# A two-layer convolution block: another order and depth for its last stage, and a different store for its last chunk

**Profile.** One profiled execution on the slowest core, in us unless ns is written; L12 is line 12 of the kernel. 1 busy time (PEld: TensorE's weight loads), 2 busy tenths in 40 slices (PEclk: granted clock), 3 DMA queues, 4 the chain that ended last, 5 costly groups with the idle time before them and its releaser, 6 DMA issues.

```text
span 348.7 us, 3830 instructions; the slowest of 8 cores (340.9 to 348.7 us)
## 1 busy us (share of the span) xinstructions
PE 265.2 (76%) x1214; PEld 136.4 (39%) x1214; DVE 244.9 (70%) x493; ACT 171.7 (49%) x261; POOL 82.4 (24%) x126
## 2 busy tenths in 40 slices
PE   0137159989999799787999998989849479699550
PEld 0137035445555445433455454444414134244210
DVE  3775774588987269458599889898884779696310
ACT  3342552252342426463256574747426968878110
POOL 6675660033303143003223100310210000001030
PEclk9985558999999879989899999999987969969865
DMA  7997220559981345810266556174521646667383
GB/s 226 306 291 221 67 68 0 160 153 237 258 255 58 109 162 177 237 25 21 60 161 179 103 189 110 45 154 149 83 100 10 99 89 99 111 99 110 78 103 62
DMA packets 26511, 45.51 MB, mean 131 GB/s; under 512 B 7092, under 2 KB 21020, under 8 KB 26492
## 3 DMA queue, kind: packets, MB, share of 16 engines
q1 hardware_dynamic: 21500, 33.99, 33.2%
q0 software_dynamic: 4992, 11.30, 20.5%
HBM read 13.43 MB, written 20.17 MB: 96 GB/s over the span
## 4 chain that ended last, share of the span: by engine, by line
PE 34%; DVE 26%; DMA 15%; ACT 9%; SPq 8%; issue 5%; POOL 1%; POOLq 0%; DVEq 0%; ACTq 0%
PE ps_md L1364 17%; DMA edge<-sums 7%; PE ps_nums L1265 6%; DVE sums L1192 5%; DMA stg<-in_xP 5%; SPq L666 5%; DVE sums L1169 4%; PE ps_md L1265 3%; PE ps_nums L1333 3%; DMA xin<-in_xP 2%; DVE ef L1043 2%; SPq L571 2%; ACT x L862 1%; DVE st L1132 1%; ACT sums L885 1%
## 5 line engine op out<-in xcount | busy, mean ns | idle before, releaser
L1364 PE MATMUL ps_md<-hl,w 128*128 128x448 f16 (+1 forms) x378 | 81.2, 360 | 2.7 <-DVE w L1118 2.7
L1364 PE MATMUL ps_md<-sh,w 128*128 128x448 f16 (+3 forms) x294 | 66.8, 369 | 10.9 <-ACT x L862 10.9
L571 POOL DMA_DIRECT2D sh<-hl x84 | 40.4, 489 | 105.8 <-PE ps_md L1364 95.8
L862 ACT ACTIVATE x<-ps_md,yb 128x448 f32<-128x448 f32 x42 | 25.9, 633 | 63.8 <-PE ps_md L1364 38.5
L1364 PEld LDWEIGHTS ps_md<-hl,w 128*128 128x128 f16 x378 | 37.5, 100 | 40.6 <-DVE w L1118 4.0
L1364 PEld LDWEIGHTS ps_md<-sh,w 128*128 128x128 f16 (+1 forms) x294 | 28.6, 100 | 42.2 <-ACT x L862 14.1
L1132 DVE BATCH_NORM_STATS2 st<-x 128x6 f32<-128x464 f32 x42 | 26.3, 638 | 25.7 <-ACT x L862 25.7
L1265 PE MATMUL ps_nums<-sums,cst 128*128 128x448 f32 x60 | 31.9, 637 | 1.0 <-DVE w L1226 1.0
L1265 PE MATMUL ps_md<-sums,cst 128*128 128x448 f32 x60 | 28.2, 568 | 0.0
L1192 DVE TENSOR_TENSOR_SCAN sums<-xq 128x464 f32<-128x464 f32 x24 | 25.2, 1104 | 0.0
L1210 DVE TENSOR_TENSOR edge<-edge 64x928 bf16<-64x928 f32 x10 | 11.9, 1190 | 15.5 <-DMA edge<-sums 15.4
(11 more groups left out here) (185 smaller groups left out, 393.9 us busy)
## 6 DMA issues: line engine op xcount, KB each, us to landing
out_xP<-x SPq DMA_DIRECT2D x14, 703.5 KB, 5.1
xin<-in_xP SPq DMA_DIRECT2D x9, 672.0 KB, 6.6
sh<-hl SPq DMA_DIRECT2D x84, 56.0 KB, 2.4
out_xP<-w POOLq DMA_DIRECT2D x5, 703.5 KB, 7.1
out_xP<-xin POOLq DMA_DIRECT2D x4, 703.5 KB, 7.1
out_xP<-stg POOLq DMA_DIRECT2D x4, 703.5 KB, 6.8
sums<-in_xP SPq DMA_DIRECT2D x4, 672.0 KB, 12.5
hl<-stg SPq DMA_DIRECT2D x3, 672.0 KB, 7.0
```

The costliest lines, as they stand in the source:

```text
L571: eng.dma_start(sh[row:row + EACH, SLOT[c], parts, 2:2 + CPX], hl[place:P:SHIFT_PERIOD, tiles, src_parts, a:a + CPX]).then_inc(ready[SLOT[ ...
L862: nc.scalar.activation(x1_rows(n, c), pixels(ps_m[m % 2][:, a:a + CPX]), ACT.Identity, bias=yb[:, n:n + 1], scale=1.0 / WS).then_inc(s_me, 1)
L1364: last = nc.tensor.matmul(ps_m[m % 2][:, 0:CPX + e], w16[0:k_rows, i, f, wpart, n * P:(n + 1) * P], rhs, start=(t == 0), stop=(t == len(te ...
```

**Old kernel.**

- median of 3 runs: 348.92 us (346.13 to 349.15)
- profiled execution: 350.6 us, span of the core shown 348.7 us
- spans of the 8 cores: 340.9 to 348.7 us
- TensorE, VectorE, ScalarE, GpSimd busy: 265.2, 244.9, 171.7, 82.4 us
- last 14 us (335 to 349): TensorE, VectorE busy: 0.63, 1.69 us

**Task.**

```python
def _L1_conv_ref(x):                      # WINDOW = (1, 5, 20)
    s = box_sum(box_sum(x, 1, w0), 2, w1)
    num = box_sum(s * s, 3, w2)
    d = box_sum(box_sum(box_sum(x * x, 1, w0), 2, w1), 3, w2)
    ...
    denum = d * norm[None, :, :, None]
    return jnp.nan_to_num(num / denum, nan=FILL)
...
x = x + _L0_conv_ref(_gn(x), ...)
x = x + _L1_conv_ref(_gn(x))
return x
```

**Change tried.** The second image's moments and normalisation are put ahead of its last window sums and of the last edge step of the first image. In the last stage, `energy`, `ssq` and `edges` run three chunks ahead of `dens` instead of two, and `fix` and `square` four instead of three. Of the four edge copies of a chunk of the second image, SyncE's queue issues two and GpSimd's two. An eviction of layer 0 waits for the window sum and the squares of its own tile only, and `energy` waits tile by tile. The last chunk of the second image is not stored after layer 0; its ratio is added to it on VectorE, and the sum is stored plainly, tile by tile, by SyncE's queue.

```diff
             f"project:{c + 2}.0 keep:{c + 2}.0 ..."
-            f"project:{c + 2}.2 keep:{c + 2}.2 window:{c + 2}@2 edge:{c + 2}"
+            f"project:{c + 2}.2 keep:{c + 2}.2 " + (f"window:{c + 2}@2 edge:{c + 2}" if c < CHUNKS - 3 else "")
             for c in range(CHUNKS - 2))
 ...
         LEFT = CHUNKS - 2
+        END = CHUNKS - 1
         ROUND_LAST = (
-            f"moments1 tile:{LEFT}.0@1 tile:{LEFT}.1@1 norm1 square:0 tile:{LEFT}.2@1 tile:{LEFT + 1}.0@1 fix:0 fix:1 "
-            f"energy:0 ssq:0 edges:0 square:1 tile:{LEFT + 1}.1@1 tile:{LEFT + 1}.2@1 energy:1 ssq:1 edges:1 square:2 "
-            f"edge:0 fix:2",
-        ) + tuple(f"energy:{c + 2} dens:{c} nums:{c} logs:{c} edge:{c + 1} ssq:{c + 2} edges:{c + 2} ratio:{c} "
-                  f"fix:{c + 3} square:{c + 3}" for c in range(CHUNKS))
+            f"moments1 tile:{LEFT}.0@1 norm1 tile:{LEFT}.1@1 square:0 edge:{END}@1 fix:0 tile:{LEFT}.2@1 energy:0 ssq:0 "
+            f"edges:0 tile:{END}.0@1 square:1 tile:{END}.1@1 fix:1 tile:{END}.2@1 window:{END} ssq:1 edge:0 energy:1 "
+            f"edges:1 square:2 fix:2 energy:2 ssq:2 edges:2 square:3 fix:3",
+        ) + tuple(f"dens:{c} nums:{c} logs:{c} energy:{c + 3} edge:{c + 1} ssq:{c + 3} edges:{c + 3} ratio:{c} "
+                  f"fix:{c + 4} square:{c + 4}" for c in range(CHUNKS))
 ...
+        def copy_edges(eng, i, c, rows, copied):
+
+            done = CHUNKS * (i - 1) + c
+            if i == B:
+                eng.wait_ge(s_zero, 3 + 1 + 2)
+
+            wait(eng, s_el, done - 1)
+            eng.wait_ge(s_sq, done + 1)
+            eng.wait_ge(s_tap, done + 1)
+            for kt, first, count, row in rows:
+                eng.dma_start(buffer(done)[1][row:row + count, :, :],
+                              buffer(done)[0][first:first + count, :, kt, :]).then_inc(copied[done % 2], 16)
 ...
+                    copy_edges(sp, i, c, EDGES if i < B else EDGES[0::2], s_e)
+                elif what == "ratio" and c == CHUNKS - 1:
+
+                    for kt in range(KT):
+                        sp.wait_ge(s_out, kt + 1)
+                        sp.dma_start(out_v[i - 1, c][:, kt, :],
+                                     ratio(CHUNKS * (i - 1) + c)[:, kt, :]).then_inc(s_last, 16)
-                elif what == "keep" and n == KT - 1:
+                elif what == "keep" and n == KT - 1 and (i, c) != (B - 1, CHUNKS - 1):
 ...
+                elif what == "edges" and i == B:
+
+                    copy_edges(pool, i, c, EDGES[1::2], s_ep)
 ...
                         act.wait_ge(s_st[c], 16)
-                        act.wait_ge(s_s[0], KT * (c + 1))
-                        act.wait_ge(s_q, c + 1)
+                    if i:
+                        act.wait_ge(s_s[0], KT * c + n + 1)
+                        act.wait_ge(s_q, KT * c + n + 1)
 ...
+                        if c == CHUNKS - 1:
+                            dve.wait_ge(s_rat, GM + KT * c + n + 1)
+                            nc.vector.tensor_tensor(r, r, x1_rows(n, c), ALU.add).then_inc(s_out, 1)
```

More of the change, by code:

```diff
@@ L493, in build @@
         s_e = [sem(f"edges_copied{b}") for b in range(2)]
+        s_ep = [sem(f"edges_copied_by_pool{b}") for b in range(2)]
         s_el = sem("edges_low_written")
@@ L501, in build @@
         s_acc = [sem(f"ratio_added{b}") for b in range(len(ratios))]
-        s_last = sem("last_ratio_added")
+        s_out = sem("last_out_written")
+        s_last = sem("last_out_stored")
         def wait(eng, s, value):
@@ L676, in _ @@
             for c in range(CHUNKS):
-                sp.wait_ge(s_st[c], 16 * B)
+                sp.wait_ge(s_st[c], 16 * (B if c < CHUNKS - 1 else B - 1))
             for b in range(len(ratios)):
@@ L713, in do @@
                     pool.dma_start(out_v[i - 1, c], ratio(done), accum_op=ALU.add).then_inc(s_acc[done % len(ratios)], 16)
-                elif what == "ratio":
+                elif what == "edges" and i == B:
+                    copy_edges(pool, i, c, EDGES[1::2], s_ep)
+                elif what == "ratio" and c < CHUNKS - 1:
                     done = CHUNKS * (i - 1) + c
                     pool.wait_ge(s_st[c], 16 * i)
[L718 to L725, removed]
+                    pool.wait_ge(s_rat, GM + KT * (c + 1))
+                    pool.dma_start(out_v[i - 1, c], ratio(done), accum_op=ALU.add).then_inc(s_acc[done % len(ratios)], 16)
                 elif what == "read" and i < 0:
@@ L871, in do @@
                     for kt in range(KT):
-                        ins = nc.scalar.activation(rows_of(squares(done)[:, kt, :], LEAD), x1_rows(kt, c), ACT.Square,
-                                                   bias=nb1[:, kt:kt + 1], scale=rs1[:, kt:kt + 1])
-                    ins.then_inc(s_q, 1)
+                        nc.scalar.activation(rows_of(squares(done)[:, kt, :], LEAD), x1_rows(kt, c), ACT.Square,
+                                             bias=nb1[:, kt:kt + 1], scale=rs1[:, kt:kt + 1]).then_inc(s_q, 1)
                 elif what == "ssq":
@@ L1185, in do @@
                     done = CHUNKS * (i - 1) + c
-                    dve.wait_ge(s_q, done + 1)
                     if i == B:
@@ L1191, in do @@
                     for kt in range(KT):
+                        dve.wait_ge(s_q, KT * done + kt + 1)
                         nc.vector.tensor_tensor_scan(buffer(done)[0][:, 1, kt, :], squares(done)[:, kt, LEAD:ROW],
@@ L1207, in do @@
                     done = CHUNKS * (i - 1) + c
-                    dve.wait_ge(s_e[done % 2], 16 * len(EDGES) * (done // 2 + 1))
+                    both = [d for d in range(done % 2, done + 1, 2)]
+                    later = [d for d in both if d >= CHUNKS]
+                    dve.wait_ge(s_e[done % 2], 16 * (len(EDGES) * (len(both) - len(later)) + len(EDGES[0::2]) * len(later)))
+                    wait(dve, s_ep[done % 2], 16 * len(EDGES[1::2]) * len(later))
                     up, down = (buffer(done)[1][a:a + LOWROW, :, :].rearrange("p q n -> p (q n)") for a in (0, LOWROW))
```

**Effect.** The edit saved 5.8% of the run time.

The changed kernel took 328.61 us (median of 4 runs) against 349.03 us for the kernel before: a ratio of 0.9415, with a 95% interval of 0.9369 to 0.9461, or 20.4 us less. The forecast was 334.4 us, with 328 to 342 as its range. One execution of the changed kernel (345.8 us), in which one die ran at a lower clock, is left out of the ratio; the median of the other three is 328.3 us.

The account below looks back on a forecast made before the run. VectorE was taken to set the pace, held in the last stage by late edge copies. Evictions 2 + order 2.1 + copies 10.0 + end 2.3 - additions 1.9 = 14.5 us, so 348.9 - 14.5 = 334.4 us, between 328 and 342.

Parts of the forecast that it names:

- Edge copies a chunk earlier and on two queues: Last stage: VectorE's two waits for edge copies, 10.0 us, should vanish as copies get a whole chunk more; TensorE starves less.
- Moments first: Ahead of the last stage: moments could start about 5.2 us earlier; a 3.14 us window sum returns later, leaving 2.1.
- Evictions per tile: Overlapped stage: VectorE's 0.84 us idle before an evicted tile's statistics, five times 4.2 us, counted as 2, TensorE nearly full.
- The end: Last three stores: plain landing 3.4 us against 5.7 accumulating gives 2.3 us; three added tensor additions cost about 1.9.
- The way to the other side: Last stage: edge copies on GpSimd's queue stand behind 703.5 KB accumulating stores, ending at 353 us; slower by over 1%: 0.04.

**Why the forecast came out as it did.**

The kernel took 328.6 us against 349.0. Three causes make up most of the 20.4 us, each shown by undoing it in the changed kernel: the schedule of the last stage (order, depth and second queue together; depth is the number of chunks prepared ahead) 338.4 - 328.6 = 9.8 us, the evictions that wait per tile 333.7 - 328.6 = 5.1 us, and the plain store of the last chunk 333.8 - 328.6 = 5.2 us. Together that is 20.1 us, nearer to 20.4 than the noise allows one to claim: taken by the ratios to the kernel before that ran beside each, they are 9.3, 4.5 and 4.6 us. What the energy steps gain by waiting per tile wasn't separated.

The largest, and the main cause, is the schedule. VectorE no longer waits for edge copies in the last stage (6.75 us before, 0 after, median of the cores), and TensorE behind it neither idles nor slows: from the first to the last ratio its idle time fell from 8.7 to 1.6 us, and its busy time from 39.8 to 34.8 us on about as many matmuls, as the mean granted clock rose from 0.86 to 0.96. So the first to the last ratio take 36.4 instead of 48.4 us; a part of that was paid ahead of it, as the first ratio comes 4.8 us later behind the start of the moments.

The forecast had the direction, and its range of 328 to 342 us held the result by 0.6 us. The sum of 14.5 us came as near as it did because its errors partly cancelled: the schedule was put at 2.1 + 10.0 = 12.1 us and gave 9.8, the evictions at 2 and gave 5.1, the end at 2.3 - 1.9 = 0.4 and gave 5.2.

- **Edge copies a chunk earlier and on two queues: said to be worth the 10.0 us that VectorE waited for them on the slowest core.** The waits went, as said. The size is near in part by luck: the median of the 8 cores was 6.75 us of waiting, and the forecast named TensorE's starving behind the copies but put no number on it. With depth and second queue alone added to the kernel before (the first steps of the last stage also in the new order), it took 341.05 against 349.92 us, 8.9 us less. What exceeds the waiting fits TensorE's sums: those right behind a late copy ran at 1.2 GHz, six of them in 4.76 us instead of 2.42. No run held the clock fixed, so the two shares aren't separated.

  What the forecast didn't see is that the parts don't add up. In the changed kernel, depth two alone costs nothing (328.3 us), one queue alone costs nothing (327.6 us), and both together 2.7 us (331.3 us); with the old order too it is 9.8 us. The four corners, in device time:

| | depth two, one queue | depth three, two queues |
|---|---|---|
| old order | 338.4 us | 332.2 us (only the moments put back) |
| new order | 331.3 us | 328.6 us |

  Depth and queue give 6.2 us with the old order and 2.7 with the new; the order gives 7.1 us without them and 3.6 with them. (In the corner of 332.2 us the first steps of the stage kept the order of the change, so the two uses of "old order" differ a little.) Beyond the copies stands another limit, TensorE, busy 34.8 of the 36.4 us. VectorE's wait for TensorE's sums was 8.9 us before and is 9.0 us in the changed kernel (2.07, 2.83 and 4.06 us, for the last three chunks). With depth two and one queue in the new order it is 4.5 us, beside 7.8 us for copies: taking those 7.8 us away doubled the other wait. With depth two alone the two are 3.3 and 3.6 us. A chunk prepared earlier is paid with a first ratio that comes 3.4 us later (32.3 against 28.9 us behind the start of the moments), and a wait on one engine becomes a wait on another. The new order doesn't take the waits for copies away (8.9 us with the whole old schedule, 7.8 us with the new order alone); by the timelines, VectorE's waits for ScalarE ahead of the first ratio fall from 6.5 to 3.4 us and those for TensorE's sums from 7.8 to 4.5 us. Which part of the order does it wasn't separated.

- **Moments first: said to be worth 5.2 us less the 3.1 us of a window sum that comes back later, 2.1 us.** Mechanism right, size too small: with the moments put back behind the last window sums and all else as in the change, the kernel took 332.2 us, 3.6 us more. The gap of 5.1 us returned. The forecast charged the window sum in full and left out the edge step of 1.2 us that moves with it; of these 4.35 us only 2.1 us showed in VectorE's stretch from the moments to its last operation, and 2.3 us filled time in which it waited.

- **Evictions per tile (ScalarE writes a tile of layer 0, then VectorE takes its statistics): 0.84 us a chunk over five chunks were read, 4.2 us, and cut to 2 because TensorE is nearly full.** The cut was the failed step. With the evictions put back to whole chunks the kernel took 333.7 us, 5.1 more, and the chunk step went from 15.3 back to 16.3 us. TensorE was nearly full, but what it idled was enough: from the first edge step of that stage to the last statistics it was busy 87.6 of 93.6 us before and 86.0 of 88.7 us after (medians of the 8 cores). In the rows of the two profile pages its matmuls waited 10.9 us for evictions before and 5.5 us after.

- **The end: 5.7 against 3.4 us of landing, 2.3 us, less 1.9 us for the added additions.** The additions were right: the last ratio step takes 3.7 instead of 1.7 us. The 2.3 us were the failed step. The time from VectorE's last operation to the end went from 11.9 to 5.8 us; with the accumulating stores put back alone (and so the store of that chunk after layer 0) the kernel took 333.8 us, 5.2 more, and that tail was 13.1 us. A median landing of one store is not the tail. Three accumulating stores are issued one behind the other by GpSimd (2.6 us), while the accumulating store of the chunk before is still under way, and the transfers run for 7.0 us behind VectorE's last operation. The three plain ones take SyncE about as long to issue (2.7 us), start while VectorE still adds the later tiles, and are through 1.9 us behind it. No run stored plainly on GpSimd's queue at the end, so what the accumulation costs and what the queue isn't separated.

- **The way to the other side, copies stuck behind the accumulating stores in GpSimd's queue, 353 us.** It did not happen: the copies on that queue landed in 2.3 to 2.8 us, and no edge step of the last stage waited for one. In the traces some were issued while a store of 703.5 KB had up to 2.1 us left to land; none was issued right behind one.

Read with the Trainium skill, the page "DMA: Bandwidth & Descriptors" ties an accumulating transfer to GpSimd and leaves plain ones to SyncE or ScalarE (section "SWDGE vs HWDGE vs iDMA"); the traces agree for the stores, as the accumulating ones stand on POOLq and the plain ones on SPq, while this kernel's plain edge copies ran on both queues. The page gives first-byte latencies of about 1 us and 0.6 us for the two paths (section "Specifications"). These differ by 0.4 us; the same 234.5 KB landed in 6.2 us on the one and 3.6 us on the other, so here the measured difference is several times that.

**What to carry to other kernels.**

Where a step waits for a copy, ask how early its result is needed and stop there: earlier issue and a second queue gave 8.9 us when added to the kernel before and 2.7 us beside a better order, where the next limit (TensorE's sums of the last chunks) took the rest. So undoing one of several remedies for the same wait can show nothing (328.3 and 327.6 against 328.6 us) although together they matter. A wait in front of TensorE can cost more than its length, as its next matmuls may run at the lower clock (4.76 against 2.42 us here). An idle bracket that repeats in every chunk was worth its full length here (4.2 us read, 5.1 measured) although TensorE was busy 87.6 of 93.6 us beside it; being nearly full was no reason to halve it. The price of a store at the very end is the time from the last computing operation to the end of the traffic, not its median landing.

**What the runs showed of the hardware.**

- Accumulating stores on GpSimd's queue moved their bytes at a lower rate than plain ones on SyncE's: at the ends of two profiles, 1.23 MB passed in 24 slices of 0.35 us (8.4 us) with the accumulating end, 147 GB/s, and 0.76 MB in 15 slices of 0.2 us (3.0 us) with the plain one, 252 GB/s. The mean busy share of the DMA engines was 0.95 in the first stretch and 0.78 in the second, so the accumulating traffic kept them no less busy at its lower rate.
- TensorE's granted clock fell to 0.50 (1.2 GHz) twice in the last stage of the kernel before, on core 0, at 303.9 and at 327.8 us, each time while it idled 3.0 to 3.2 us behind a late copy, and went back to 1.00 (2.4 GHz) after it had been busy again. Six sums took 4.76 and 4.58 us at the lower level and 2.42 us at the higher. From the first to the last ratio the mean clock was 0.96 in the changed kernel and 0.89 with the whole old schedule put back (8.9 us of VectorE's waits for copies); with all copies on one queue alone it stayed at 0.96, though 4.3 us of such waits were there.
- From the last traffic to the end of the span 4.4 us pass in the changed kernel on core 5 (320.0 to 324.4 us) and 5.5 us with the accumulating end on core 7 (326.4 to 331.9 us), in which no engine computes. This differs by core: from VectorE's last operation to the end it is 4.9 to 7.5 us over the 8 cores of the changed kernel. No experiment here removed it.
